# A norm limit taken as a minimum over pairs, with one reciprocal and VectorE reductions

## The chip, the cores and the metric

The kernel runs on one core of a Trainium2 chip. The metric is the device time in microseconds (us) of one execution; the median of three runs is 330.79 us. The engines are TensorE (PE in the profile; its weight loads are PEld), VectorE (DVE), ScalarE (ACT), GpSimd (POOL) and SyncE (SP, here only for transfers). Each has its own in-order queue, and the queues wait for each other by semaphores.

## The reference, cut to what matters

Two layers follow each other. The first is a recurrence over 8 chunks of 64 tokens (8 batches, width 128): each batch has a memory matrix M, and each chunk reads it and then updates it. The second is a mixture of 8 experts with the top 2 chosen per token. Both end in a layer norm.

```python
def step(M, chunk):                       # 8 steps, each needs the M of the one before
    ...                                   # eta, alpha, gate: one number per batch and chunk
    outputs = jnp.einsum('bci,boi->bco', chunk, M)
    err = value_gen(outputs).mean(axis=1) - jnp.einsum('boi,bi->bo', M, k_mean)
    M_new = alpha * M + eta * err[:, :, None] * k_mean[:, None, :]
    M_new = gate * M_new + (1.0 - gate) * M
    M_norm = jnp.sqrt(jnp.sum(M_new * M_new, axis=(-2, -1), keepdims=True))
    scale = jnp.minimum(MAX_NORM / (M_norm + 1e-06), 1.0)      # MAX_NORM = 30
    return (M_new * scale, outputs)
...
x = _layernorm(x + value_gen(outs))
...                                       # router: softmax of 8 logits, the two largest kept
h = gelu(jnp.einsum('nc,efc->enf', rn, w1), approximate=False)
out = jnp.einsum('enc,ne->nc', jnp.einsum('enf,ecf->enc', h, w2), comb)
x = _layernorm(x + out)
```

## The kernel before, in words

One chunk of all batches is a group g of 512 tokens; there are G = 8 groups. The expert layer of group p and the memory's step of group g = p + 1 run in one pass, interleaved by hand: each engine has a function `body(p, parity)` that lists its steps in order. Pass 0 is written out with the setup, passes 1 to 4 run in a loop of two turns with two passes each (their group number is a register), and passes 5 to 7 are written out (their group number is a constant). Pass p includes a memory update (`u`) only for p up to 5, the router of group p + 1 (`c`) for p up to 6.

The memory is kept unscaled (`mt`), with a factor per batch, `scale` (128 partitions x 8 batches, the same value in all partitions). At the start of a group VectorE multiplies the read of the memory by it (`scaled_outputs`, L955, two instructions into `ot`), forms `scale_d = decay * scale` (`decayed_scale`, L935), its reciprocal `scale_i` (`inverse_scale`, L939) and `err_scale = lrate * scale_i` (`error_scale`, L944). After the update, ScalarE squares the memory with a sum per partition (`norm_squares`, L581), TensorE sums over the partitions (`norm`, L1411), and then the norm's steps follow, VectorE's in the function `norm(step, g)`: NORM_IN copies the sum out of PSUM (L914); NORM_ROOT is GpSimd's, a power of 0.5 (`norm_root`, L425); NORM_MULT multiplies by `scale_d` (L918); NORM_ADD adds 1e-6 (L920); NORM_INV is the reciprocal (L922); NORM_MIN is times 30 and the minimum with 1 (L924); SCALE multiplies by `scale_d` into `scale` (L926). Each step waits for the one before by a semaphore (`norm_step`).

These steps are spread over VectorE's queue at the end of a pass. In a pass with all parts the order there is: NORM_IN, the weighing of experts 4 and 5 (`weigh`, L816), h_low(13), NORM_MULT, shift(2, p-1) (L850, a layer norm's offset), NORM_ADD, L_SCALED (L862, the logits out of PSUM), NORM_INV, L_LOGIT (L869, quarter), L_MAX (L871, lmax), `compare` (L890 beats, L891 ties), h_low(14), L_DOWN (L865), h_low(15), L_INV (L873), weigh(6), L_HALF (L876), NORM_MIN, L_EXP (L878), `rank_sum` (L896), SCALE, L_ESUM (L880), L_EINV (L882), `keep_two` (L902, kept), `routing` (L908, comb). The next pass begins with `scaled_outputs`. h_low(n) (L801) is the low part of a hidden block, a subtraction over 128x512; those of even n from 2 to 12 are GpSimd's (L407).

GpSimd's queue there is: power(2, p-1) (L394, the root that shift(2) needs), `norm_root`, h_low(12), y_add(4) (L402, an accumulation over 128x512), `lower_ties` (L430) and `ahead` (L435), which wait for ties, y_add(5), y_add(6), each waiting for the one before it, and of the next pass h_low(2) and `add_inputs` (L413), which waits for `ot`. TensorE's queue has, after the last expert's matmuls of the pass before: three first blocks of the experts, `turn_comb` (L1415, waits for comb), the fourth block, `hidden` (L1343, waits for `ot`), two more blocks and second matmuls, `value` (L1349), which VectorE's sum rt (L995) waits for, and later `turn_error` (L1367).

## Time and profile before

| | before |
|---|---|
| runs, us | 330.83, 330.79, 327.09; median 330.79 |
| profiled execution, us | 328.93, its span 326.9 |
| busy time in the span, us | PE 272.9, DVE 282.7, ACT 213.0, POOL 226.7 |
| instructions | 4800, of them DVE 709, POOL 186 |
| granted TensorE clock, mean | 0.953 |

The busy shares are means over the span. The profile's timeline shows for each instruction its start, its duration, the line, the operation, and what is written from what; in brackets stands the idle time of the engine before it and what ended that. A duration of VectorE or GpSimd contains what the instruction waits for once it has been issued; neighbouring instructions of an engine overlap by some 0.04 to 0.1 us, so an operation's cost in a row of others is a little less than its duration. Only the durations of one line at different places show what such an operation takes without a wait.

### The profile page before, as it was taken

How to read it: one execution, taken by the hardware profiler on the slowest of the kernel's cores; microseconds unless marked ns; L12 is line 12 of the kernel's file. 1: busy time of each engine (PE TensorE's matmuls, PEld its weight loads, DVE VectorE, ACT ScalarE, POOL GpSimd, SP SyncE). 2: the span in 40 equal slices, each digit the busy share in tenths (PEclk: the TensorE clock that was granted, in tenths of full speed). 3: DMA queues.
4: the chain of work that ended last, by engine and by line, in shares of the span. 5: the costliest groups of instructions: out<-in, count | busy, mean ns of one | idle time of the engine just before them, and what ended most of it. 6: DMA issues, size and time to landing. Idle time of an engine off the chain costs nothing.

```text
span 326.9 us, 4800 instructions
## 1 busy us (share of the span) xinstructions
PE 272.9 (83%) x1281; PEld 201.5 (62%) x1281; DVE 282.7 (86%) x709; ACT 213.0 (65%) x608; POOL 226.7 (69%) x186
## 2 busy tenths in 40 slices
PE   0877968899989698996989888996988979999950
PEld 0344836676757566683757656774757758678730
DVE  1899699899899978998699978999789987998893
ACT  2368668847686746954677736955587758688542
POOL 1541584997978766787587874878587887878861
PEclk9988599999999979998999979999899999989997
DMA  7940006000700061001700042000700033006000
GB/s 227 417 179 3 0 0 261 1 0 5 258 0 0 35 217 42 1 2 38 253 0 0 32 146 112 0 0 35 257 0 3 32 107 153 1 32 239 23 33 32
DMA packets 8756, 25.96 MB, mean 79 GB/s; under 512 B 1184, under 2 KB 2208, under 8 KB 8736
## 3 DMA queue, kind: packets, MB, share of 16 engines
q1 hardware_dynamic: 8304, 25.53, 21.7%
q10 hardware_dynamic: 432, 0.20, 0.2%
q8 instruction: 8, 0.13, 0.2%
q14 instruction: 12, 0.10, 0.1%
HBM read 23.49 MB, written 2.23 MB: 79 GB/s over the span
## 4 chain that ended last, share of the span: by engine, by line
DVE 34%; PE 29%; POOL 18%; issue 13%; ACT 4%; DMA 2%; POOLq 0%; SPq 0%; DVEq 0%; ACTq 0%
POOL acc L402 8%; PE hp L1437 4%; POOL h_lo L407 4%; DVE ln L850 4%; DVE h_lo L801 4%; PE hp L1439 4%; PE hp L1438 4%; PE ca L1343 3%; DVE ym L816 3%; POOL ln L394 3%; PE yp L1464 3%; POOL nrm L425 3%; PE yp L1457 2%; PE yp L1458 2%; DVE kept L902 2%
## 5 line engine op out<-in xcount | busy, mean ns | idle before, releaser
L560 ACT ACTIVATE h_hi<-hp 128x512 fp32r<-128x512 f32 x128 | 76.7, 599 | 50.1 <-PE hp L1439 26.5
L402 POOL TENSOR_TENSOR acc<-acc,ym 128x512 f32<-128x512 f32 x54 | 76.7, 1420 | 13.0 <-DVE ym L816 11.6
L566 ACT ACTIVATE h_full<-hp 128x512 f32<-128x512 f32 x128 | 77.3, 604 | 0.0
L407 POOL TENSOR_TENSOR h_lo<-h_full,h_hi 128x512 fp32r<-128x512 f32 x48 | 66.7, 1395 | 6.6 <-ACT h_full L566 6.0
L801 DVE TENSOR_TENSOR h_lo<-h_full,h_hi 128x512 fp32r<-128x512 f32 x80 | 67.1, 847 | 0.0
L1437 PE MATMUL hp<-x1t_hi,w_hi 128*128 128x512 f32 x128 | 58.9, 460 | 1.4 <-POOL w_lo L389 0.9
L394 POOL TENSOR_TENSOR ln<-ln,c_half 128x4 f32<-128x4 f32 x24 | 24.4, 1018 | 45.3 <-DVE ln L838 45.2
L1457 PE MATMUL yp<-h_hi,w_hi 128*128 128x512 f32 x128 | 54.9, 429 | 0.2 <-issue 0.2
L1439 PE MATMUL hp<-x1t_lo,w_hi 128*128 128x512 f32 x128 | 52.3, 409 | 0.0
L1438 PE MATMUL hp<-x1t_hi,w_lo 128*128 128x512 f32 x128 | 52.1, 407 | 0.0
L1458 PE MATMUL yp<-h_hi,w_lo 128*128 128x512 f32 x128 | 51.8, 404 | 0.0
L1464 PE MATMUL yp<-h_lo,w_hi 128*128 128x512 f32 x128 | 44.7, 433 | 7.1 <-DVE h_lo L801 7.1
L816 DVE TENSOR_TENSOR ym<-yp,combb 128x512 f32<-128x512 f32 x56 | 37.2, 672 | 2.2 <-PE yp L1464 2.1
L1464 PEld LDWEIGHTS yp<-h_lo,w_hi 128*128 128x128 f32 x128 | 22.8, 191 | 16.2 <-DVE h_lo L801 9.8
L1437 PEld LDWEIGHTS hp<-x1t_hi,w_hi 128*128 128x128 f32 x128 | 25.3, 198 | 11.1 <-issue 5.1
L1457 PEld LDWEIGHTS yp<-h_hi,w_hi 128*128 128x128 f32 x128 | 25.4, 198 | 7.5 <-DVE ym L816 1.4
L1438 PEld LDWEIGHTS hp<-x1t_hi,w_lo 128*128 128x128 f32 x128 | 25.2, 197 | 7.3 <-issue 2.8
L1439 PEld LDWEIGHTS hp<-x1t_lo,w_hi 128*128 128x128 f32 x128 | 25.0, 195 | 6.0
L1458 PEld LDWEIGHTS yp<-h_hi,w_lo 128*128 128x128 f32 x128 | 25.2, 197 | 5.3 <-issue 0.2
L413 POOL TENSOR_TENSOR ox<-ot,xt 128x512 f32<-128x512 f32 x8 | 16.7, 2084 | 7.4 <-DVE ot L955 7.4
L573 ACT ACTIVATE x<-ca,ln,ln 128x128 f32<-128x128 f32 x32 | 14.2, 453 | 9.0 <-DVE ln L850 9.0
L581 ACT ACTIVATE msq<-mt 128x128 f32<-128x128 f32 x56 | 16.6, 298 | 2.8 <-DVE mt L1050 2.8
(172 smaller groups left out, 520.0 us busy)
## 6 DMA issues: line engine op xcount, KB each, us to landing
combb<-comb_dram SPq DMA_DIRECT2D x32, 512.0 KB, 5.3
xt<-in_x_chan SPq DMA_DIRECT2D x4, 520.0 KB, 8.3
xtok<-in_x_tok SPq DMA_DIRECT2D x4, 512.0 KB, 7.6
out_dev<-xtok SPq DMA_DIRECT2D x7, 256.0 KB, 2.0
combb<-in_w1t SPq DMA_DIRECT2D x2, 512.0 KB, 11.2
combb<-in_w2t SPq DMA_DIRECT2D x2, 512.0 KB, 12.7
out_dev<-xtok SPq DMA_DIRECT2D x2, 128.0 KB, 1.7
cst<-in_consts SPq DMA_DIRECT2D x1, 169.0 KB, 5.2
```

The costliest lines, as they stand in the source:

```text
L402: pool.tensor_tensor(acc[parity][:], acc[parity][:], ym[:, (e - 1) % YM_RING, :], ALU.add).then_inc(y_added[(e - 1) // 2], 1)
L407: pool.tensor_tensor(h_lo[:, n % H_RING, :], h_full[:, n % FULL_RING, :], h_hi[:, n % H_RING, :].bitcast(F32), ALU.subtract).then_inc(h_lo ...
L560: act.activation(h_hi[:, n % H_RING, :], hp[n % H_BANKS][:], ACT.Gelu)
L566: act.activation(h_full[:, n % FULL_RING, :], hp[n % H_BANKS][:], ACT.Gelu).then_inc(h_full_set[n // FB], 1)
L801: dve.tensor_tensor(h_lo[:, n % H_RING, :], h_full[:, n % FULL_RING, :], h_hi[:, n % H_RING, :].bitcast(F32), ALU.subtract).then_inc(h_lo_ ...
L816: dve.tensor_tensor(dst, yp[e % Y_BANKS][:], combb[parity][:, e, :], ALU.mult).then_inc(y_weighted[e // 2], 1)
L1437: pe.matmul(hp[n % H_BANKS][:], w1_hi[:, e, part], x1t_hi[parity][:], start=True, stop=False)
L1438: pe.matmul(hp[n % H_BANKS][:], w1_lo[:, e, part], x1t_hi[parity][:], start=False, stop=False)
L1439: pe.matmul(hp[n % H_BANKS][:], w1_hi[:, e, part], x1t_lo[parity][:], start=False, stop=True).then_inc(w1_mm[e], 1)
L1457: pe.matmul(yp[e % Y_BANKS][:], w2_hi[:, e, k, :], h_hi[:, n % H_RING, :], start=(k == 0), stop=False)
L1458: pe.matmul(yp[e % Y_BANKS][:], w2_lo[:, e, k, :], h_hi[:, n % H_RING, :], start=False, stop=False)
L1464: last = pe.matmul(yp[e % Y_BANKS][:], w2_hi[:, e, k, :], h_lo[:, (FB * e + k) % H_RING, :], start=False, stop=(k == FB - 1))
```

## The change

The limit of the norm is computed in another order. With s = decayed scale and n = root of the sum of squares, the scale of the next group was min(30 / (n s + 1e-6), 1) s; it is now min(1 / (n/30 + 1e-6/(30 s)), s). ScalarE's squares carry the factor 1/30, so that the root is n/30. GpSimd's `norm_root` first multiplies the reciprocal of s by the constant 1e-6/30 into one half of a pair, `norm_guard[:, :, 1]`, and the root goes into the other half. VectorE then sums the pair (NORM_SUM, a tensor_reduce), takes one reciprocal into `limits[:, :, 0]` (NORM_INV), and takes the minimum over the pair with s, which `decayed_scale` has put into `limits[:, :, 1]` (SCALE, a tensor_reduce). NORM_MULT, NORM_ADD and NORM_MIN are gone. `decayed_scale` and `error_scale` become tensor_reduce with a product over a pair (decay and scale; rate and inverse). These pairs have a place for each group, so that `scaled_outputs`, SCALE and `inverse_scale` address them by the group number. `rate_th` takes the room of `r2`.

In VectorE's queue NORM_SUM has the place of NORM_MULT, NORM_INV and SCALE keep theirs, and the places of NORM_ADD and NORM_MIN are empty; in pass 0 the same holds with its own order. GpSimd's new product stands ahead of the root in `norm_root`, after a wait for `inverse_scale` of the same group.

```diff
-NORM_IN, NORM_ROOT, NORM_MULT, NORM_ADD, NORM_INV, NORM_MIN, SCALE = range(7)
-NORM_STEPS = 7
+NORM_IN, NORM_ROOT, NORM_SUM, NORM_INV, SCALE = range(5)
+NORM_STEPS = 5
...
-        rate_th = sb("rate_th", [P, TOK])
+        r2 = sb("r2", [P, TILES, D])
+        rate_th = r2[:].rearrange("p q c -> p (q c)")
...
-        decay = sb("decay", [P, G * B])
-        lrate = sb("lrate", [P, G * B])
+        decay_scale = sb("decay_scale", [P, G * B, 2])
+        lrate_inverse = sb("lrate_inverse", [P, G * B, 2])
+        decay, lrate = decay_scale[:, :, 0], lrate_inverse[:, :, 0]
...
+        c_guard = sb("c_guard", [P, B])
...
-        nrm = [sb(f"nrm{i}", [P, B]) for i in range(6)]
+        norm2, norm_sum = sb("norm2", [P, B]), sb("norm_sum", [P, B])
+        norm_guard = sb("norm_guard", [P, B, 2])
+        limits = sb("limits", [P, B, 2])
...
         def group(t, g):

-            return t[:, bass.ds(g * B, B)] if not isinstance(g, int) else t[:, g * B:(g + 1) * B]
+            return t[:, bass.ds(g * B, B), :] if not isinstance(g, int) else t[:, g * B:(g + 1) * B, :]
...
-            pool.memset(scale[:], 1.0).then_inc(const_set, 1)
-            pool.wait_ge(const_set, 6)
+            pool.memset(decay_scale[:, 0:B, 1], 1.0).then_inc(const_set, 1)
+            pool.memset(c_guard[:], 1e-6 / MAX_NORM).then_inc(const_set, 1)
+            pool.wait_ge(const_set, 7)
...
             def norm_root(g):
+                pool.wait_ge(si_set, g + 1)
+                pool.tensor_tensor(norm_guard[:, :, 1], group(lrate_inverse, g)[:, :, 1], c_guard[:], ALU.mult)
                 wait_event(pool, norm_step, NORM_IN, NORM_STEPS, g)
-                pool.tensor_tensor(nrm[1][:], nrm[0][:], c_root[:], ALU.pow).then_inc(norm_step[NORM_ROOT // 2], 1)
+                pool.tensor_tensor(norm_guard[:, :, 0], norm2[:], c_root[:], ALU.pow).then_inc(norm_step[NORM_ROOT // 2], 1)
...
-                    last = act.activation(msq[:, b, :], mt[:, b, :], ACT.Square, accum_out=mss[:, b:b + 1])
+                    last = act.activation(msq[:, b, :], mt[:, b, :], ACT.Square, scale=1.0 / MAX_NORM, accum_out=mss[:, b:b + 1])
...
                 if step == NORM_IN:
                     dve.wait_ge(ss_mm, g + 1)
-                    op = dve.tensor_copy(nrm[0][:], ss_ps)
+                    op = dve.tensor_copy(norm2[:], ss_ps)
                 else:
                     wait_event(dve, norm_step, step - 1, NORM_STEPS, g)
-                if step == NORM_MULT:
-                    op = dve.tensor_tensor(nrm[2][:], nrm[1][:], scale_d[:], ALU.mult)
-                elif step == NORM_ADD:
-                    op = dve.tensor_scalar(nrm[3][:], nrm[2][:], 1e-6, None, ALU.add)
+                if step == NORM_SUM:
+                    op = dve.tensor_reduce(norm_sum[:], norm_guard[:], AX_X, ALU.add)
                 elif step == NORM_INV:
-                    op = dve.reciprocal(nrm[4][:], nrm[3][:])
-                elif step == NORM_MIN:
-                    op = dve.tensor_scalar(nrm[5][:], nrm[4][:], MAX_NORM, 1.0, ALU.mult, ALU.min)
+                    op = dve.reciprocal(limits[:, :, 0], norm_sum[:])
                 elif step == SCALE:
-                    op = dve.tensor_tensor(scale[:], nrm[5][:], scale_d[:], ALU.mult)
+                    op = dve.tensor_reduce(group(decay_scale, g + 1)[:, :, 1], limits[:], AX_X, ALU.min)
                 op.then_inc(norm_step[step // 2], 1)
...
-                dve.tensor_tensor(scale_d[:], group(decay, g), scale[:], ALU.mult).then_inc(sd_set, 1)
+                dve.tensor_reduce(limits[:, :, 1], group(decay_scale, g), AX_X, ALU.mult).then_inc(sd_set, 1)
...
-                dve.reciprocal(scale_i[:], scale_d[:]).then_inc(si_set, 1)
+                dve.reciprocal(group(lrate_inverse, g)[:, :, 1], limits[:, :, 1]).then_inc(si_set, 1)
...
-                dve.tensor_tensor(err_scale[:], group(lrate, g), scale_i[:], ALU.mult).then_inc(es_set, 1)
+                dve.tensor_reduce(err_scale[:], group(lrate_inverse, g), AX_X, ALU.mult).then_inc(es_set, 1)
...
-                                             scale[:, part].unsqueeze(2).to_broadcast([P, HALF, AUG]), ALU.mult)
+                                             group(decay_scale, g)[:, part, 1].unsqueeze(2).to_broadcast([P, HALF, AUG]), ALU.mult)
...
                 if u:
-                    norm(NORM_MULT, g)
+                    norm(NORM_SUM, g)
                 shift(2, p - 1)
-                if u:
-                    norm(NORM_ADD, g)
                 if c:
                     logit(L_SCALED, g)
...
-                if u:
-                    norm(NORM_MIN, g)
                 if c:
                     logit(L_EXP, g)
                     rank_sum(g)
```

## Rows read from the trace of the kernel before

**Rows 1.** The page, chain that ended last, shares of the span by engine
```profile
DVE 34%; PE 29%; POOL 18%; issue 13%; ACT 4%; DMA 2%; POOLq 0%; SPq 0%; DVEq 0%; ACTq 0%
```

**Rows 2.** Timeline of TensorE: start us, duration us, line, operation, out<-in, [idle before <-releaser]
```profile
114.06 0.28 PE L1415 MATMUL small<-cst,comb 128*32 128x128 f32 x1 [2.61 <-DVE comb L908]
...
119.68 1.02 PE L1349 MATMUL cb<-hid,vw2h 128*128 128x512 f32 x2
...
128.71 0.28 PE L1367 MATMUL small<-cst,err_r 128*24 128x128 f32 x1 [1.31 <-DVE err_r L1022]
...
263.59 0.28 PE L1415 MATMUL small<-cst,comb 128*32 128x128 f32 x1 [2.52 <-DVE comb L908]
...
267.62 1.02 PE L1349 MATMUL cb<-hid,vw2h 128*128 128x512 f32 x2
```

**Rows 3.** Instructions that write the tile nrm: ns min/median/max, first and last start
```profile
L918 DVE TENSOR_TENSOR nrm<-nrm,scale_d x7: 157/1248/1255, 35.8 to 253.3; 128x8 f32<-128x8 f32 x7
```

**Rows 4.** Timeline of VectorE, pass p = 2
```profile
126.19 1.90 DVE L850 SCALAR_TENSOR_TENSOR ln<-ln,ln 128x4 f32<-128x4 f32 x1
...
141.02 1.25 DVE L918 TENSOR_TENSOR nrm<-nrm,scale_d 128x8 f32<-128x8 f32 x1 [0.27 <-POOL nrm L425]
142.20 0.15 DVE L850 SCALAR_TENSOR_TENSOR ln<-ln,ln 128x4 f32<-128x4 f32 x1
142.31 1.20 DVE L920 TENSOR_SCALAR nrm<-nrm 128x8 f32<-128x8 f32 x1
...
144.33 0.42 DVE L891 TENSOR_TENSOR ties<-quarter 128x256 f32<-128x256 f32 x1
...
147.25 1.03 DVE L924 TENSOR_SCALAR nrm<-nrm 128x8 f32<-128x8 f32 x1
...
148.65 1.03 DVE L926 TENSOR_TENSOR scale<-nrm,scale_d 128x8 f32<-128x8 f32 x1
...
149.91 1.02 DVE L902 SCALAR_TENSOR_TENSOR kept<-rank,exps 128x32 f32<-128x32 f32 x1
151.03 0.21 DVE L908 TENSOR_TENSOR comb<-kept,einv 128x32 f32<-128x32 f32 x1
```

**Rows 5.** Timeline of GpSimd, pass p = 2
```profile
139.35 1.64 POOL L425 TENSOR_TENSOR nrm<-nrm,c_root 128x8 f32<-128x8 f32 x1
140.95 1.31 POOL L407 TENSOR_TENSOR h_lo<-h_full,h_hi 128x512 fp32r<-128x512 f32 x1
142.21 1.27 POOL L402 TENSOR_TENSOR acc<-acc,ym 128x512 f32<-128x512 f32 x1
...
146.95 2.70 POOL L402 TENSOR_TENSOR acc<-acc,ym 128x512 f32<-128x512 f32 x2
```

**Rows 6.** Timeline of VectorE, pass p = 6, which has no norm
```profile
288.17 0.42 DVE L891 TENSOR_TENSOR ties<-quarter 128x256 f32<-128x256 f32 x1
...
291.67 0.18 DVE L880 TENSOR_REDUCE esum<-exps 128x4 f32<-128x32 f32 x1
...
291.97 0.18 DVE L902 SCALAR_TENSOR_TENSOR kept<-rank,exps 128x32 f32<-128x32 f32 x1
292.26 1.35 DVE L908 TENSOR_TENSOR comb<-kept,einv 128x32 f32<-128x32 f32 x1
```

**Rows 7.** Groups of GpSimd by form: out<-in xcount | busy us, mean ns | idle
```profile
L421 POOL TENSOR_TENSOR kcur<-krow,c_one 24x128 fp32r<-24x128 f32 x7 | 3.1, 448 | 0.0
```

**Rows 8.** Timeline of GpSimd, pass p = 6
```profile
290.80 2.73 POOL L402 TENSOR_TENSOR acc<-acc,ym 128x512 f32<-128x512 f32 x2
```

**Rows 9.** Windows: stretch, busy PE, PEld, DVE, ACT, POOL, granted clock, DMA
```profile
116.00:118.00 2.00, 2.00 (x5) 1.27 (x4) 1.47 (x4) 1.31 (x3) 1.34 (x1) 0.50 0.27 95
...
128.70:133.00 4.30, 4.29 (x17) 2.85 (x18) 4.30 (x6) 4.30 (x19) 3.58 (x3) 1.00 0.00 2
...
264.00:268.00 4.00, 4.00 (x16) 2.76 (x15) 3.39 (x7) 2.53 (x5) 3.36 (x2) 1.00 0.27 85
```

**Rows 10.** Timeline of VectorE, pass p = 0
```profile
74.39 1.17 DVE L924 TENSOR_SCALAR nrm<-nrm 128x8 f32<-128x8 f32 x1
```

More of the change, by code:

```diff
@@ L169, in build @@
         mss = sb("mss", [P, B])
-        scale = sb("scale", [P, B])
-        scale_d = sb("scale_d", [P, B])
-        scale_i = sb("scale_i", [P, B])
         err_scale = sb("err_scale", [P, B])
-        nrm = [sb(f"nrm{i}", [P, B]) for i in range(6)]
+        norm2, norm_sum = sb("norm2", [P, B]), sb("norm_sum", [P, B])
+        norm_guard = sb("norm_guard", [P, B, 2])
+        limits = sb("limits", [P, B, 2])
         ot = sb("ot", [P, B, AUG])
@@ L218, in build @@
         acc = [sb(f"acc{i}", [P, TOK]) for i in range(2)]
-        r2 = sb("r2", [P, TILES, D])
         def result(g):
@@ L528, in rates @@
                     act.wait_ge(lr_sum, i)
-                act.activation(rate_th[:], rate_ps[:], ACT.Tanh, scale=0.5, bias=lr_bias[:, 0:1]).then_inc(lr_tanh, 1)
+                act.activation(rate_th, rate_ps[:], ACT.Tanh, scale=0.5, bias=lr_bias[:, 0:1]).then_inc(lr_tanh, 1)
             def sum_rows(i):
@@ L730, in token_weights @@
                 part = slice(i * STAT_TILES, (i + 1) * STAT_TILES)
-                dve.wait_ge(const_set, 6)
+                dve.wait_ge(const_set, 7)
                 if i >= 2:
@@ L762, in sum_rates @@
                 dve.wait_ge(lr_tanh, i + 1)
-                dve.tensor_reduce(rate_sum[:], rate_th[:].rearrange("p (b c) -> p b c", c=CHUNK), AX_X, ALU.add).then_inc(lr_sum, 1)
+                dve.tensor_reduce(rate_sum[:], rate_th.rearrange("p (b c) -> p b c", c=CHUNK), AX_X, ALU.add).then_inc(lr_sum, 1)
             def mask_rates(i):
@@ L930, in decayed_scale @@
                 if isinstance(g, int) and g == 0:
-                    dve.wait_ge(const_set, 6)
+                    dve.wait_ge(const_set, 7)
                     dve.wait_ge(coef_set, 1)
@@ L949, in scaled_outputs @@
                 if isinstance(g, int) and g == 0:
-                    dve.wait_ge(const_set, 6)
+                    dve.wait_ge(const_set, 7)
                 else:
@@ L1109, in _ @@
             split_w2(2, 3)
-            norm(NORM_MULT, 0)
-            norm(NORM_ADD, 0)
+            norm(NORM_SUM, 0)
             logit(L_SCALED, 0)
@@ L1114, in _ @@
             logit(L_LOGIT, 0)
-            norm(NORM_MIN, 0)
             logit(L_MAX, 0)
@@ L1170, in _ @@
             logit(L_DOWN, 1)
-            norm(NORM_MULT, 1)
+            norm(NORM_SUM, 1)
             logit(L_INV, 1)
@@ L1182, in _ @@
             weigh(5, 0, 0)
-            norm(NORM_ADD, 1)
             norm(NORM_INV, 1)
-            norm(NORM_MIN, 1)
             h_low(14, 0)
```

## Prediction

> **What bounds the kernel now.** I read the page first. The chain that ended last is shared out over VectorE, TensorE and GpSimd [rows 1]; no engine is the bound alone, so an edit is worth what it takes out of the places where they wait for each other. I looked for such a place in the timeline of a steady pass of the expert loop. The passes p = 1 to 5 all end with the same tail, at 104 to 114, 141 to 151, 179 to 189, 216 to 226 and 253 to 263 us. In it VectorE hardly pauses from the norm's root to `comb` and `ot`, while TensorE has run out of work: its turn of `comb` starts after 2.61 us of idle time [rows 2]. What shortens VectorE's tail brings the next pass forward by as much, up to 2.6 us a pass.
>
> The tail is long because small operations wait. The product of the norm takes 157 ns at best and 1248 in the median [rows 3]. Laid beside GpSimd's timeline, each long one ends within 0.05 us of a GpSimd instruction: the product (141.02 to 142.27) with GpSimd's h_lo, the guard addition (142.31 to 143.51) with an accumulation, the minimum (to 148.28) with the first and the new scale (to 149.68) with the second of two more accumulations; `kept` (149.91 to 150.93) waits likewise [rows 4, 5]. These all read two SBUF inputs, or are a tensor_scalar from SBUF. Reductions don't wait: esum takes 0.18 us while an accumulation runs [rows 6, 8]. The Trainium skill ("SBUF — State Buffer", section "Who interferes with whom") says that a VectorE instruction with two SBUF inputs or in a two-port mode and a GpSimd instruction that reads SBUF exclude each other for a whole instruction, and that tensor_reduce never contends; these rows agree.
>
> **The change, part by part.** Four waiting operations of each norm go: the product and the addition become one reduction (NORM_SUM), the minimum and the last product another (SCALE). In the tail of p = 2 they took 1.25 + 1.20 + 1.03 + 1.03 = 4.5 us [rows 4]; with two reductions at 0.18, as esum [rows 6], the naive gain would be 4.1 us a tail. I don't take it, because such a wait belongs to GpSimd's instruction and passes to the next VectorE operation of the waiting kind. So I walk this tail again.
>
> *GpSimd's guard.* norm_root gets a 128x8 product ahead of the root, on the engine that the tail waits for. `kcur`, 128 elements a lane, takes 0.45 us [rows 7], an accumulation of 512 takes 1.27 [rows 5]: 2.1 ns per element and 0.18 fixed, an estimate of 0.2 us. Bounds: nothing, if it fits in ahead of the root's input; 1.64, the root itself, which has the same shape [rows 5]. I take 0.2, as it is a product like `kcur`. The root and GpSimd's h_lo and accumulation behind it end 0.2 later: h_lo near 142.45, the accumulation at 143.7.
>
> *First half.* NORM_SUM runs at once (0.18). Behind it stands shift(2, p-1), a two-input operation of 0.15 that before slipped in between two GpSimd instructions [rows 4, 5]. It now does the waiting, to 142.45. Logits, reciprocal, quarter and lmax are free of waits and end near 143.0. Then `beats` has two SBUF inputs and should wait for the accumulation until 143.7. With 0.3 us each for `beats` and `ties` (0.42 less their overlap), `ties` ends near 144.3 where it ended at 144.75 [rows 4]: 0.45 gained out of 2.4.
>
> *Second half.* Here the trace holds its own experiment: pass p = 6 has the router but no norm. From the end of `ties` to the end of `comb` it takes 288.59 to 293.61 = 5.02 us [rows 6], against 144.75 to 151.24 = 6.49 in p = 2 [rows 4]. In p = 6 `kept` comes as the first of two accumulations ends, runs unhindered (0.18), and `comb` waits for the second (1.35) [rows 6, 8]. The changed tail has one more reduction, SCALE, some 0.12 us from start to start, but `comb` waits for the same accumulation either way. So this half gains 1.5, and a tail 0.45 + 1.5 = 1.9 us. Five tails: 9.5.
>
> *The clock.* After its 2.6 us of idle time TensorE's granted clock is 0.50 (1.2 GHz) over part of the next work behind p = 1 to 4; behind p = 5, after 2.52 us, it stays at 1.00 (2.4 GHz) [rows 2, 9]. From the turn of `comb` to the value matmul L1349, for which the sum rt waits, it is 114.06 to 119.68 = 5.62 us in the slow case and 263.59 to 267.62 = 4.03 in the other [rows 2]. The stall of 1.31 us that ends at 128.71 is followed by a clock of 1.00 [rows 2, 9]. With 1.9 us off, 0.7 of idle time is left, well under 1.31, so I expect the four falls to go: 4 x 1.6 = 6.4 us. Bounds: 0 and 6.4.
>
> *The rest.* Group 1's norm ends in p = 0: its minimum takes 1.17 us [rows 10], but the h_lo behind it is of the waiting kind and inherits most of that; I take 0.3 (0 to 1.4). Group 0's I take at 0 (0 to 1): TensorE reaches its scaled outputs late, in order behind the first expert's blocks. `decayed_scale` and `error_scale` cost as reductions what they cost where they didn't wait. The pairs make some addresses in the loop register-computed (`ot`, SCALE, the inverse): I take 0.3 against the change in all, since most of it is done while the engine is still busy; without that cover it would be some tenths a pass. The square's factor, one more memset and the room shared by `rate_th` and `r2` are free: the first is inside an activation, the second under the input loads, and the third's uses lie far apart.
>
> Sum: 9.5 + 6.4 + 0.3 - 0.3 = 15.9 us. The profiled execution took 328.93 (span 326.9), which gives 313; the median of the runs shown is 330.79, which gives 315. I predict 314. The Trainium skill ("VectorE: DVE Perf Modes", section "Rules for kernel authors") calls tensor_reduce VectorE's slowest operation, to be restructured away on a hot path, which speaks against the change: by it each converted operation loses. At this size the rows give 0.18 against 0.16 us; four conversions in each of five tails would cost 0.4, and the sum would be 15.5.
>
> **Rivals.**
> - *The gap is missed.* `kept` must arrive before the second accumulation takes hold; in p = 6 it came at 291.97 for an end near 292.1 [rows 6, 8], and SCALE brings it 0.12 later. If it misses, it and then `comb` wait: 1.2 more, a tail gains 0.7, some 2 us of idle time stay and with them some falls of the clock: 3.5 to 10 us off, 320 to 326. For it: a margin of about 0.1 us. Against: GpSimd waits for its own first sum before the second, which leaves a gap. Chance 0.12.
> - *shift loses its turn* to the accumulation: `ties` ends 0.2 later than before, a tail gains 1.3, and the clock recovers: 6.4 + 6.4 off, 317. For it: the other shift, at 126.19, sits through 1.90 us [rows 4]. Against: at this spot the product got in. Chance 0.1.
> - *`beats` doesn't wait*, as no row shows it beside a reading GpSimd instruction: 0.65 more per tail, 311. Chance 0.1.
> - *Slower: the guard is dear.* It delays root, h_lo and accumulation one for one, so a tail loses once the guard takes over 0.2 + 1.9 = 2.1 us. Its operands are every second element; if that doubled the root's 1.64 to 3.3, five tails and group 1 would lose 1.2 each and the clock nothing: 338. Against: `kcur` at 0.45. Chance 0.04.
> - *The reductions don't help*, since pairs or minima wait too: 0 to 2 us off, about 330. Against: esum beside an accumulation [rows 6, 8]. Chance 0.04.
>
> **How the numbers follow.** The forecast has 0.6; its own range, with guard and clock at their nearer bounds, is 311 to 320. Leaving out the slower and the unhelped case and half of the missed gap, the range is 309 to 324. Two per cent, about what can be told from no change, is 6.6 us, so faster means under 324.2: 0.6 + 0.1 + 0.1 + half of 0.12 = 0.86, of which I keep 0.84; same 0.12; slower 0.04.
>
> **What would show it.** Right: NORM_SUM and SCALE near 0.2 us; shift(2) and `beats` now long; `kept` short and `comb` near 1.3; TensorE idle 0.7 before the turn of `comb` in place of 2.6; granted clock 1.00 behind p = 1 to 4; a guard of 0.2. Wrong: `kept` still at 1 us (gap missed), new falls of the clock elsewhere, or a guard near 1.6.

## The result, and the profile after

The changed kernel takes 315.3 us (median of 4 runs, 313.7 to 319.94), the kernel before 330.81 beside it (327.09 to 332.54). The ratio is 0.9551 with the interval [0.9441, 0.966]: faster. The forecast was 314. The profiled execution takes 315.31 us for a span of 313.1, against 328.93 for 326.9 before: 13.8 us of span have gone. Ratios leave out disturbed executions, so a ratio below need not be the quotient of the two medians.

From the page of the changed kernel, the busy time of the engines and the chain that ended last (shares of the span):

```profile
span 313.1 us, 4812 instructions
...
PE 267.7 (85%) x1281; PEld 198.2 (63%) x1281; DVE 274.4 (88%) x695; ACT 214.0 (68%) x608; POOL 226.4 (72%) x194
...
DVE 36%; PE 28%; POOL 15%; issue 13%; ACT 4%; DMA 2%; POOLq 0%; SPq 0%; DVEq 0%; ACTq 0%
```

VectorE lost 14 instructions and GpSimd gained 8, seven products for the guard and one memset. The chain is still shared among the same three engines [rows 1]; no engine took over. So the time is in the hand-overs again. The tail of p = 2 in VectorE's timeline (start, duration in us, engine, line, operation, out<-in, idle time before and what ended it):

```profile
136.06 0.67 DVE L804 TENSOR_TENSOR h_lo<-h_full,h_hi 128x512 fp32r<-128x512 f32 x1
137.17 0.17 DVE L921 TENSOR_REDUCE norm_sum<-norm_guard 128x8 f32<-128x16 f32 x1 [0.44 <-POOL norm_guard L428]
137.26 1.15 DVE L853 SCALAR_TENSOR_TENSOR ln<-ln,ln 128x4 f32<-128x4 f32 x1
...
138.90 1.00 DVE L893 TENSOR_TENSOR beats<-quarter 128x256 f32<-128x256 f32 x1
139.82 0.41 DVE L894 TENSOR_TENSOR ties<-quarter 128x256 f32<-128x256 f32 x1
...
143.32 0.16 DVE L925 TENSOR_REDUCE decay_scale<-limits 128x16 f32 x1
143.40 0.18 DVE L883 TENSOR_REDUCE esum<-exps 128x4 f32<-128x32 f32 x1
...
143.70 0.18 DVE L905 SCALAR_TENSOR_TENSOR kept<-rank,exps 128x32 f32<-128x32 f32 x1
143.98 1.25 DVE L911 TENSOR_TENSOR comb<-kept,einv 128x32 f32<-128x32 f32 x1
145.13 0.41 DVE L954 TENSOR_TENSOR ot<-ca,decay_scale 128x260 f32<-128x260 f32 x1
```

GpSimd's timeline over the same stretch, same columns:

```profile
135.34 0.20 POOL L426 TENSOR_TENSOR norm_guard<-lrate_inverse,c_guard 128x8 f32<-128x8 f32 x1
135.50 1.64 POOL L428 TENSOR_TENSOR norm_guard<-norm,c_root 128x8 f32<-128x8 f32 x1
137.10 1.29 POOL L408 TENSOR_TENSOR h_lo<-h_full,h_hi 128x512 fp32r<-128x512 f32 x1
138.35 1.27 POOL L403 TENSOR_TENSOR acc<-acc,ym 128x512 f32<-128x512 f32 x1
...
142.45 2.71 POOL L403 TENSOR_TENSOR acc<-acc,ym 128x512 f32<-128x512 f32 x2
145.23 1.29 POOL L408 TENSOR_TENSOR h_lo<-h_full,h_hi 128x512 fp32r<-128x512 f32 x1
146.47 1.75 POOL L414 TENSOR_TENSOR ox<-ot,xt 128x512 f32<-128x512 f32 x1
```

NORM_SUM (0.17) and SCALE (0.16) run at once. The shift behind NORM_SUM ends at 138.41, with GpSimd's h_lo (138.39); `beats` takes 1.00 where its twin `ties` takes 0.41; `kept` finds the gap between the two accumulations (0.18, where it took 1.02 before [rows 4]); and `comb` ends with the second accumulation (145.23 and 145.16). The Trainium skill ("SBUF — State Buffer", section "Who interferes with whom") lets only instructions with two SBUF inputs or in a two-port mode wait like this, never a tensor_reduce; the trace agrees, with the same NORM_SUM at 0.17 us here and at 1.23 us as a two-input addition in the run e1_sum_tt below. But not every GpSimd instruction holds VectorE up here: h_lo at 136.06 reads two SBUF inputs and takes 0.67 us while GpSimd's root runs (135.50 to 137.14), and 0.67 to 0.68 beside the root of every tail in both traces. For the root, then, the rule as the prediction quotes it, that the two exclude each other, does not hold.

Now the stretch behind `comb`. VectorE:

```profile
146.08 2.69 DVE L804 TENSOR_TENSOR h_lo<-h_full,h_hi 128x512 fp32r<-128x512 f32 x2
...
149.30 0.67 DVE L984 SCALAR_TENSOR_TENSOR hid<-th,ca 128x512 f32<-128x512 f32 x1
...
151.23 0.68 DVE L994 TENSOR_TENSOR rt<-cb,ox 128x512 f32<-128x512 f32 x1
```

TensorE, in its timeline, with the value matmul L1340 (L1349 before):

```profile
145.29 0.28 PE L1406 MATMUL small<-cst,comb 128*32 128x128 f32 x1 [0.62 <-DVE comb L911]
...
150.03 1.13 PE L1340 MATMUL cb<-hid,vw2h 128*128 128x512 f32 x2 [0.52 <-DVE hid L984]
```

And the windows view (stretch and length in us; busy time of PE, PEld, DVE, ACT, POOL; granted clock; DMA share; GB/s):

```profile
101.00:105.00 4.00, 4.00 (x16) 3.42 (x17) 3.53 (x10) 1.26 (x4) 4.00 (x4) 0.58 0.00 0
109.00:113.00 4.00, 4.00 (x19) 3.03 (x17) 3.37 (x11) 3.34 (x7) 2.25 (x3) 1.00 0.00 1
144.00:148.00 4.00, 3.38 (x14) 2.11 (x13) 4.00 (x7) 2.84 (x6) 3.93 (x3) 1.00 0.02 4
```

TensorE's idle time before the turn of `comb` is 0.62 us instead of 2.6 [rows 2] (0.58 to 0.65 in p = 2 to 5; in p = 1 TensorE itself comes 0.82 us after `comb`), and its clock behind p = 1 to 4 stays at 1.00, the 2.4 GHz level [rows 9]. But from the turn to the value matmul it is now 150.03 - 145.29 = 4.74 us, not the 4.03 of the pass without a fall [rows 2]: TensorE waits for `hid`, and `hid` stands behind two h_lo that together take 2.69 us.

In the kernel before, the same pair took 1.27 us. Its hand-over in pass p = 5, VectorE's timeline:

```profile
264.31 1.27 DVE L801 TENSOR_TENSOR h_lo<-h_full,h_hi 128x512 fp32r<-128x512 f32 x2
```

and GpSimd's:

```profile
259.24 2.71 POOL L402 TENSOR_TENSOR acc<-acc,ym 128x512 f32<-128x512 f32 x2
261.91 1.27 POOL L407 TENSOR_TENSOR h_lo<-h_full,h_hi 128x512 fp32r<-128x512 f32 x1
264.27 2.48 POOL L413 TENSOR_TENSOR ox<-ot,xt 128x512 f32<-128x512 f32 x1 [1.10 <-DVE ot L955]
```

There GpSimd was done with its h_lo at 263.18, before `comb` ended at 263.54, and sat idle for 1.10 us until `ot` was written. That was its lead over VectorE. A tail 2.15 us shorter used it up: now GpSimd's h_lo starts only as `comb` ends, its `ox` comes right behind, and VectorE's two h_lo wait for both (to 146.5 and 148.2).

All of the 13.8 us, from the same intervals in both traces (`comb` of p = 6 is the last; rt and the root count from their starts, `comb` and `ties` to or from their ends; a minus is time saved):

| stretch | before, us | after, us | sum |
|---|---|---|---|
| start to the end of `comb` of p = 0 | 72.63 | 71.99 | -0.64 |
| end of `comb` of p = 0 to rt (group 1's norm) | 10.70 | 10.42 | -0.28 |
| root to the end of `ties`, p = 1 to 5 | 5.39 to 5.40 | 4.72 to 4.73 | -3.3 |
| end of `ties` to the end of `comb`, p = 1 to 5 | 6.50 to 6.51 | 5.00 to 5.02 | -7.5 |
| rt to root, behind p = 0 to 4 | 18.60 to 18.78 | 18.57 to 18.75 | +0.2 |
| `comb` to rt, behind p = 1 to 4 | 6.73, 7.26, 6.73, 6.80 | 6.19, 6.00, 5.97, 5.94 | -3.4 |
| `comb` to rt, behind p = 5 | 5.15 | 5.99 | +0.84 |
| end of `comb` of p = 6 to the end of the span | 33.3 | 33.6 | +0.3 |

The stretch left out, from rt behind p = 5 to the end of `comb` of p = 6, takes 24.9 us in both.

### The profile page after: what moved, and what is told of

It reads as the page before. It is cut to its first block, busy times and chain, and to the rows that moved or that the text cites. A ratio compares the mean times of both kernels' runs of the same rounds, so it can differ in the third digit from the quotient of the medians.

```text
span 313.1 us, 4812 instructions
## 1 busy us (share of the span) xinstructions
PE 267.7 (85%) x1281; PEld 198.2 (63%) x1281; DVE 274.4 (88%) x695; ACT 214.0 (68%) x608; POOL 226.4 (72%) x194
## 4 chain that ended last, share of the span: by engine, by line
DVE 36%; PE 28%; POOL 15%; issue 13%; ACT 4%; DMA 2%; POOLq 0%; SPq 0%; DVEq 0%; ACTq 0%
POOL acc L403 7%; DVE h_lo L804 7%; DVE ln L853 5%; DVE ym L819 4%; PE hp L1428 4%; POOL h_lo L408 3%; PE hp L1430 3%; PE hp L1429 3%; PE yp L1455 3%; PE cb L1340 2%; PE yp L1448 2%; PE yp L1449 2%; POOL norm_guard L428 2%; DMA xt<-in_x_chan 2%; POOL ln L395 2%
## 5 line engine op out<-in xcount | busy, mean ns | idle before, releaser
L403 POOL TENSOR_TENSOR acc<-acc,ym 128x512 f32<-128x512 f32 x54 | 79.5, 1472 | 12.3 <-DVE ym L819 10.9
L804 DVE TENSOR_TENSOR h_lo<-h_full,h_hi 128x512 fp32r<-128x512 f32 x80 | 74.7, 942 | 0.0
L408 POOL TENSOR_TENSOR h_lo<-h_full,h_hi 128x512 fp32r<-128x512 f32 x48 | 67.7, 1416 | 7.1 <-ACT h_full L569 6.2
L1428 PE MATMUL hp<-x1t_hi,w_hi 128*128 128x512 f32 x128 | 56.9, 445 | 1.7 <-POOL w_lo L390 0.9
L1448 PE MATMUL yp<-h_hi,w_hi 128*128 128x512 f32 x128 | 53.5, 418 | 0.2 <-issue 0.2
L1429 PE MATMUL hp<-x1t_hi,w_lo 128*128 128x512 f32 x128 | 51.3, 401 | 0.0
L1430 PE MATMUL hp<-x1t_lo,w_hi 128*128 128x512 f32 x128 | 51.3, 401 | 0.0
L1449 PE MATMUL yp<-h_hi,w_lo 128*128 128x512 f32 x128 | 50.9, 397 | 0.0
L1448 PEld LDWEIGHTS yp<-h_hi,w_hi 128*128 128x128 f32 x128 | 24.4, 191 | 6.9 <-DVE ym L819 1.4
L853 DVE SCALAR_TENSOR_TENSOR ln<-ln,ln 128x4 f32<-128x4 f32 x16 | 18.5, 1154 | 1.1 <-POOL ln L395 1.1
```

The costliest lines, as they stand in the source:

```text
L403: pool.tensor_tensor(acc[parity][:], acc[parity][:], ym[:, (e - 1) % YM_RING, :], ALU.add).then_inc(y_added[(e - 1) // 2], 1)
L408: pool.tensor_tensor(h_lo[:, n % H_RING, :], h_full[:, n % FULL_RING, :], h_hi[:, n % H_RING, :].bitcast(F32), ALU.subtract).then_inc(h_lo ...
L804: dve.tensor_tensor(h_lo[:, n % H_RING, :], h_full[:, n % FULL_RING, :], h_hi[:, n % H_RING, :].bitcast(F32), ALU.subtract).then_inc(h_lo_ ...
L1428: pe.matmul(hp[n % H_BANKS][:], w1_hi[:, e, part], x1t_hi[parity][:], start=True, stop=False)
L1429: pe.matmul(hp[n % H_BANKS][:], w1_lo[:, e, part], x1t_hi[parity][:], start=False, stop=False)
L1430: pe.matmul(hp[n % H_BANKS][:], w1_hi[:, e, part], x1t_lo[parity][:], start=False, stop=True).then_inc(w1_mm[e], 1)
```

## Experiments

Account A is the prediction's: a short operation that reads two inputs waits until GpSimd's present instruction ends, a reduction doesn't, and what no longer waits hands its wait to the next one that does. The letters of its rivals are those of the expectations. Every kernel ran beside the kernel before on the same chip.

**Is it the kind of instruction, and does the wait pass on?** The first run turns one reduction of the changed kernel back into a two-input operation, at the spot where a waiting operation stands right behind it; the second does the same at the spot where nothing behind it had waited.

```diff
-                    op = dve.tensor_reduce(norm_sum[:], norm_guard[:], AX_X, ALU.add)
+                    op = dve.tensor_tensor(norm_sum[:], norm_guard[:, :, 0], norm_guard[:, :, 1], ALU.add)
```

> The changed kernel with NORM_SUM as a tensor_tensor again, the rest as changed. Theory A (a wait of VectorE belongs to GpSimd's instruction and passes to the next operation of the waiting kind): NORM_SUM now waits some 1.2 us for GpSimd's h_lo and shift(2), which waits there in the changed kernel, slips in behind it; ties ends at the same place, so the time stays at 315 within 1.5 us. Theory B (each waiting operation costs its own wait): five tails get 1.1 us longer, 320 to 321.

Measured 316.8 us (316.22 to 319.83), ratio 0.9575 [0.9482, 0.9668]. VectorE's timeline of e1_sum_tt, p = 2:

```profile
135.72 1.23 DVE L921 TENSOR_TENSOR norm_sum<-norm_guard 128x8 f32<-128x8 f32 x1 [0.44 <-POOL norm_guard L428]
136.88 0.15 DVE L853 SCALAR_TENSOR_TENSOR ln<-ln,ln 128x4 f32<-128x4 f32 x1
...
137.52 0.93 DVE L893 TENSOR_TENSOR beats<-quarter 128x256 f32<-128x256 f32 x1
```

The addition waits 1.23 us, and the shift behind it drops from 1.15 to 0.15. Root to the end of `ties` is 4.73 to 4.74 us in the passes p = 2 to 5, as with the reduction. In p = 1 the shift did not get in behind the addition: it waited 1.29 us for the accumulation, and the stretch is 5.38 us, as long as before the change. So the wait belongs to GpSimd's instruction, and NORM_SUM as a reduction, by itself, gains nothing in four tails of five and 0.65 us in the fifth. A holds; B had 320 to 321.

```diff
-                    op = dve.tensor_reduce(group(decay_scale, g + 1)[:, :, 1], limits[:], AX_X, ALU.min)
+                    op = dve.tensor_tensor(group(decay_scale, g + 1)[:, :, 1], limits[:, :, 0], limits[:, :, 1], ALU.min)
```

> The changed kernel with SCALE as a tensor_tensor minimum, the rest as changed. Theory A: SCALE waits only about 0.4 us for the first of the last two accumulations, but kept then comes after the second has begun and waits for it, and comb waits for the next pass's h_lo on GpSimd: ties to comb goes from 5.0 to about 6.2 us, TensorE's idle time before the turn of comb to 1.8; five tails cost 6 us, less what the later ox gives back (up to 0.8 a pass), plus falls of the clock if 1.8 us is enough for them: 318 to 324. Theory B: only SCALE's own wait counts, 0.4 us in each of five tails: 317.

Measured 319.95 us (319.54 to 326.23), ratio 0.9654 [0.9575, 0.9734]. VectorE's timeline of e2_scale_tt, p = 3:

```profile
183.81 0.45 DVE L925 TENSOR_TENSOR decay_scale<-limits 128x8 f32 x1
...
184.49 1.22 DVE L905 SCALAR_TENSOR_TENSOR kept<-rank,exps 128x32 f32<-128x32 f32 x1
185.81 1.22 DVE L911 TENSOR_TENSOR comb<-kept,einv 128x32 f32<-128x32 f32 x1
```

SCALE itself waits little, but `kept` now comes too late for the gap, waits 1.22 us, and so does `comb`. The end of `ties` to the end of `comb` is 6.32 us or a little more in four tails of five (5.01 in the changed kernel). A holds; B had 317. Here the conversion is worth 1.3 us a tail, and the large share of the second half's 1.5 hangs on that one gap. By a rule of the Trainium skill ("VectorE: DVE Perf Modes", section "Rules for kernel authors"), tensor_reduce is VectorE's slowest operation and is to be restructured away; here doing so took 1.3 us more in those tails.

**What does a fall of the clock cost?** In e2_scale_tt TensorE again stood idle before the turn of `comb`, and its clock fell behind some passes and not behind others. TensorE's timeline of e2_scale_tt, turn and value matmul of p = 3 and of p = 4:

```profile
187.09 0.28 PE L1406 MATMUL small<-cst,comb 128*32 128x128 f32 x1 [1.95 <-DVE comb L911]
...
192.68 1.02 PE L1340 MATMUL cb<-hid,vw2h 128*128 128x512 f32 x2
...
223.63 0.28 PE L1406 MATMUL small<-cst,comb 128*32 128x128 f32 x1 [1.96 <-DVE comb L911]
...
227.63 1.02 PE L1340 MATMUL cb<-hid,vw2h 128*128 128x512 f32 x2
```

5.59 us against 4.00 within one execution, with a granted clock of 0.72 over 187 to 193 us and of 1.00 over 223.5 to 228; p = 5 and p = 1 repeat the pair with 5.60 and 4.02. A fall is worth 1.6 us where nothing else takes its place, the size that the prediction had taken from the kernel before. `comb` to rt is 6.71 with a fall and 5.11 to 5.13 without. In these four passes GpSimd stood idle for 0.8 to 0.9 us ahead of its `ox`. In p = 2 it did not, VectorE's h_lo waited as in the changed kernel, and the turn to the value matmul took 5.50 us at a clock of 1.00: the time behind `comb` hangs on GpSimd's lead as well as on the clock.

The third run went at the falls from the side of the kernel before: TensorE gets work for its idle time, and VectorE's queue stays as it is. The block first(3), which gets the count as an argument, is computed four times over.

```diff
-                first(3, p, parity)
+                first(3, p, parity, 4)
```

> The kernel before with TensorE's fourth block of each pass (first(3), ahead of the turn of comb) computed four times over into the same place, some 2.1 us of extra matmuls in the 2.6 us in which TensorE is idle; VectorE's tail is as before. Theory A: the granted clock stays at 1.00 behind p = 1 to 4, and the turn of comb to the value matmul goes from 5.6 to about 4.0 us: 4 x 1.6 us less, 324.5. Rival C (the falling clock is hidden, the change's gain is all VectorE's): 331, unchanged, with the clock at 1.00.

Measured 333.19 us (328.19 to 339.9), ratio 1.0116 [1.0027, 1.0205]. Windows of e3_fill:

```profile
104.00:108.00 4.00, 4.00 (x16) 3.32 (x16) 3.73 (x8) 1.09 (x2) 3.74 (x3) 0.57 0.02 4
...
151.00:154.00 3.00, 3.00 (x15) 2.35 (x14) 1.98 (x8) 1.34 (x3) 2.03 (x2) 1.00 0.00 0
```

The stretch from the turn to the value matmul is 4.00 to 4.03 us in every pass, as A said. But the turn itself now comes 1.8 us after `comb` in three passes of five and 4.1 in a fourth, since the filling work takes longer than the gap, and falls show up at other places of the pass. VectorE's tail did not keep its length either: in three passes the end of `ties` to the end of `comb` is 5.7 us, not 6.5. The falls behind `comb` are gone and the time with them isn't. A's 324.5 did not come, and C's 331 came with a later turn, so this run is inconclusive on the price.

**What does the guard cost?** The guard is made a constant, so GpSimd's product goes; the kernel leaves out the division of the guard by the decayed scale.

```diff
-                pool.wait_ge(si_set, g + 1)
-                pool.tensor_tensor(norm_guard[:, :, 1], group(lrate_inverse, g)[:, :, 1], c_guard[:], ALU.mult)
```

> The changed kernel without GpSimd's product ahead of the root: the guard's half of the pair is set once to 1e-6/30, so the guard isn't divided by the decayed scale (that part of the computation is left out). Theory A (the first half of the tail is GpSimd's chain of root, h_lo and accumulation): root, h_lo, accumulation and the end of beats come 0.16 us earlier in each of five tails, 314.3, about 1 us less. Rival D (VectorE sets the tail, the guard is hidden): no change, 315.3, and the tail from NORM_IN to comb as long as with it.

Measured 321.85 us (316.09 to 324.28), ratio 0.9593 [0.9469, 0.9716]. Rt to root is 18.42 us instead of 18.58, so the product costs 0.16. No gain in the total can be seen: in two tails of the profiled execution `kept` missed the gap and took 1.26 and 1.28 us, the clock lay at 0.52 from 209 to 219 us, and `comb` to rt took 7.17 us behind p = 1 and 7.66 behind p = 4.

**Does the new algebra matter, or only the kind of instruction?** All seven old steps stay in their old order, but each one that waited becomes a tensor_reduce over a pair; GpSimd has no product.

```diff
-                if step == NORM_SUM:
-                    op = dve.tensor_reduce(norm_sum[:], norm_guard[:], AX_X, ALU.add)
+                if step == NORM_MULT:
+                    op = dve.tensor_reduce(norm_one[:, :, 0], trio[:, :, 0:2], AX_X, ALU.mult)
+                elif step == NORM_ADD:
+                    op = dve.tensor_reduce(norm_sum[:], norm_one[:], AX_X, ALU.add)
...
+                elif step == NORM_MIN:
+                    op = dve.tensor_reduce(trio[:, :, 2], limits[:], AX_X, ALU.min)
                 elif step == SCALE:
-                    op = dve.tensor_reduce(group(decay_scale, g + 1)[:, :, 1], limits[:], AX_X, ALU.min)
+                    op = dve.tensor_reduce(group(decay_scale, g + 1)[:, :, 1], trio[:, :, 1:3], AX_X, ALU.mult)
```

> One part alone: the old order of the limit (root times decayed scale, plus guard, reciprocal, minimum with 1, times decayed scale: five steps behind the root), every step a reduction over a pair or a reciprocal, and no product on GpSimd. Theory A (what counts is that no step waits for GpSimd, not how many there are): the first half is hidden behind GpSimd's h_lo and accumulation as with two steps; in the second half the minimum adds 0.12 us ahead of kept, which then comes at the edge of the gap between the last two accumulations. If it still gets in, 314 to 316, the same as the changed kernel; if it misses, up to 1.3 us a tail, 316 to 321. Rival E (the smaller count of steps is the gain): two more steps and the waits they had, half the gain or more is lost, 322 or above.

> The changed kernel once more, on the chip of the three runs beside it. All theories: 313 to 317 us; tails with ties to comb at 5.0 us, comb to rt at 6.0 us.

Measured 319.41 us (315.71 to 320.81), ratio 0.9734 [0.9585, 0.9884]; the changed kernel on the same chip 315.17 (312.36 to 320.53), 0.9563 [0.941, 0.9717]. The intervals overlap, though their middles, 2.7 and 4.4% off the kernel before, are not the same. E, with 322 or above, falls. In the trace the halves of the tail are the changed kernel's: root to the end of `ties` 4.72 to 4.73 us, the end of `ties` to the end of `comb` 5.00 in three tails, 5.28 and 5.29 in the two where `kept` missed the gap. VectorE's timeline of e6_pairs_old_algebra, p = 2, one of these two:

```profile
142.49 1.25 DVE L905 SCALAR_TENSOR_TENSOR kept<-rank,exps 128x32 f32<-128x32 f32 x1
143.84 0.22 DVE L911 TENSOR_TENSOR comb<-kept,einv 128x32 f32<-128x32 f32 x1
```

and GpSimd's:

```profile
140.97 2.71 POOL L405 TENSOR_TENSOR acc<-acc,ym 128x512 f32<-128x512 f32 x2
145.51 2.52 POOL L410 TENSOR_TENSOR h_lo<-h_full,h_hi 128x512 fp32r<-128x512 f32 x1 [1.82 <-ACT h_full L569]
```

Missing the gap costs 0.28 us here, because only `kept` waits: GpSimd's next h_lo stood 1.82 us for its input, so `comb` found GpSimd idle. In e2_scale_tt, where `comb` waited too, the miss cost 1.3. What shortened the tail is the kind of instruction; the shorter formula by itself is not needed for that. Where the total is longer, the trace has one place besides the missed gap: behind p = 1 and p = 4 `comb` to rt is 7.16 us at a granted clock of 1.00, since one more h_lo ahead of rt waits (1.70 us, at 113.40 in p = 1). Whether the formula is worth a few tenths a pass, these times don't tell.

**What sets rt now?** h_low(1) is moved behind weigh(7) and the silu, so that `hid` has one h_lo less in front.

```diff
                 h_low(0, p)
-                h_low(1, p)
                 weigh(7, p - 1, 1 - parity)
                 if c:
                     silus(g)
+                h_low(1, p)
```

> The changed kernel with h_low(1) moved behind weigh(7) and the silu on VectorE. Theory F (the recovered clock's gain is half given back because h_low(0) and h_low(1), ahead of the silu, now wait for GpSimd's ox, which comes at once behind its h_lo): hid comes earlier, comb to rt goes from 6.0 to about 5.15 us in passes 2 to 6, 0.8 x 5 = 4 us less, 311. Rival G (comb to rt is set by TensorE's order, the long h_low(1) is hidden): comb to rt stays at 6.0, 315.

Measured 315.66 us (313.54 to 317.38), ratio 0.9654 [0.9529, 0.978]. VectorE's timeline of e7_hlow1, p = 2:

```profile
147.01 0.69 DVE L984 SCALAR_TENSOR_TENSOR hid<-th,ca 128x512 f32<-128x512 f32 x1 [0.22 <-ACT th L589]
...
148.33 1.65 DVE L804 TENSOR_TENSOR h_lo<-h_full,h_hi 128x512 fp32r<-128x512 f32 x1
...
150.50 0.67 DVE L994 TENSOR_TENSOR rt<-cb,ox 128x512 f32<-128x512 f32 x1
```

`hid` is early and the value matmul comes 4.0 us after the turn. Yet `comb` to rt stays at 6.06 to 6.13 in p = 2 to 4: h_low(3), ahead of rt in VectorE's queue, now meets GpSimd's next h_lo (148.03 to 149.43) and takes 1.65 us. The wait has passed on once more. F, which had 311, falls; G's number holds, but by this route. Behind p = 0 the same move makes `comb` to rt longer, 11.49 us instead of 10.42.

On top of that, GpSimd's guard becomes a function of its own and goes ahead of power(1, g), where it is off the norm's path (in pass 0 likewise).

```diff
+                if u:
+                    guard(g)
                 if c:
                     power(1, g)
```

> As e7_hlow1, and GpSimd's guard product put ahead of power(1, g), where GpSimd waits about 1 us for VectorE. Theory A: the root starts 0.16 us earlier in five tails, about 0.8 us less than e7_hlow1. Rival D: the same as e7_hlow1.

Measured 316.92 us (314.01 to 319.61), ratio 0.9624 [0.9465, 0.9782]. Rt to root is 18.42 (18.58 without), the passes from p = 2 on 34.23 to 34.34 us (34.38 to 34.45 in three of e7_hlow1): the guard is off the path for 0.15 a pass, which the times can't show. In the trace the gain of the passes is lost ahead of them: from the first `comb` to that of p = 1 it takes 64.96 us, the changed kernel 63.88.

Then h_low(3) goes behind rt too and h_low(5) behind the statistics that follow it; h_low(1) stays behind `hid`:

```diff
-                h_low(3, p)
                 if u:
                     silu_sums(g)
                 if c:
                     memory_residual(g)
-                h_low(5, p)
+                h_low(3, p)
...
                     row_variance(0, g)
+                h_low(5, p)
                 weigh(0, p, parity)
```

> The changed kernel with VectorE's order after ot made h_low(0), weigh(7), silu, h_low(1), inverse, silu sums, rt, h_low(3), the statistics of r, h_low(5), and the guard early as in e8. Theory F2 (the wait that ate half of the clock's gain passes from h_low(1) to h_low(3), which still stands ahead of rt; only with both behind does rt follow TensorE): comb to rt 5.1 to 5.4 us in passes without a fall of the clock, where the changed kernel has 6.0; passes of 33.5 us, 309 to 312. Rival G (some other chain, the silu or ox itself, sets rt): comb to rt stays near 6.0, 314 to 316.

Measured 317.85 us (313.89 to 320.68), ratio 0.9655 [0.9553, 0.9756]. VectorE's timeline of e9_rt_first, p = 2 (its lines stand six further down):

```profile
155.02 0.69 DVE L1000 TENSOR_TENSOR rt<-cb,ox 128x512 f32<-128x512 f32 x1 [0.59 <-PE cb L1345]
```

Now rt waits for TensorE alone, and `comb` to rt is 5.11 to 5.17 us in four passes, the 5.15 of the kernel before without a fall. This settles where the rest of the clock's gain had gone: h_lo ahead of `hid` and rt cost 0.8 us a pass. Rt to root grew by 0.4 behind p = 1 to 3, and the passes p = 2 to 4 are 33.84 to 34.12 us. The total shows none of it: from the first `comb` to that of p = 1 it takes 66.25 us instead of 63.88, with the clock at 0.50 over 95.9 to 99.3 us, and p = 5 takes 35.51, with the clock at 0.51 over 232.4 to 235.9.

The last step takes GpSimd's accumulation away from `beats`, by moving y_add(4) behind lower_ties:

```diff
-                y_add(4, p, parity)
                 if c:
                     lower_ties(g)
                     ahead(g)
+                y_add(4, p, parity)
```

> As e9_rt_first, and GpSimd's y_add(4) moved behind lower_ties and ahead. Theory A (beats waits for that accumulation behind h_lo): beats runs at about 0.42 as the root's h_lo ends, root to the end of ties goes from 4.73 to about 4.1 us, ties to comb stays at 5.0; 0.6 us less in each of five tails, 306 to 309. Rival H (the accumulation's time is only moved to where kept and comb wait for it): ties to comb gets longer by as much, no change against e9_rt_first.

Measured 313.75 us (312.88 to 316.27), ratio 0.9635 [0.9558, 0.9713]. VectorE's timeline of e10_add4_later, p = 3:

```profile
172.73 0.42 DVE L899 TENSOR_TENSOR beats<-quarter 128x256 f32<-128x256 f32 x1
```

and GpSimd's:

```profile
175.69 4.17 POOL L403 TENSOR_TENSOR acc<-acc,ym 128x512 f32<-128x512 f32 x3
179.82 1.75 POOL L408 TENSOR_TENSOR h_lo<-h_full,h_hi 128x512 fp32r<-128x512 f32 x1
181.53 1.30 POOL L414 TENSOR_TENSOR ox<-ot,xt 128x512 f32<-128x512 f32 x1
```

`beats` takes 0.42, root to the end of `ties` 4.15 us instead of 4.73. But the accumulation now makes three in a row, GpSimd's h_lo and `ox` start later still behind `comb`, and rt to root grows to 19.64 us, from 18.6 in the changed kernel and 18.97 in e9_rt_first. The passes p = 3 to 5 take 34.3 us, no less than in e9_rt_first: GpSimd's work was only put later. A's 306 to 309 didn't come; H, which had the end of `ties` to the end of `comb` longer, falls too, as that stayed at 5.03.

A last pair on one chip, the changed kernel and e10_add4_later again:

> The changed kernel beside e10 on one chip, in more rounds. All theories: 312 to 317 us where no fall of the clock lies in its loop's critical parts.

> e10 again (guard early, h_low(1), h_low(3) and h_low(5) behind what rt needs, y_add(4) behind ahead), beside the changed kernel. Theory I (its passes of 34.3 us against 34.45 and its shorter tail are mostly paid for by a longer way from rt to the root): within 1 % of the changed kernel. Rival J (the rearrangement is a gain that scatter hid): 1.5 to 3 us faster than the changed kernel, 310 to 313.

Measured 319.22 (314.94 to 322.8), ratio 0.9639 [0.9569, 0.9709], and 319.65 (312.48 to 322.27), without a ratio. By these times they can't be told apart, as I said; the lowest, 314.94 and 312.48, leave J open. No version here clearly beats the changed kernel.

## Why the forecast came out, and the terms that were wrong

- **Waits pass on; the naive 4.1 us a tail is refused.** Right. Five tails went from 11.9 to 9.74 us, 2.15 each, or 2.0 once the guard's 0.16 is taken off, against 1.9 forecast. The shift (1.15) and `beats` (1.00) took the waits over, as walked; e1_sum_tt shows it by giving the wait back.
- **First half, 0.45.** It gained 0.66 less the guard's 0.16 = 0.5.
- **Second half, 1.5.** It gained 1.49. The pass p = 6 was a true copy of what the tail would become, and e2_scale_tt shows that the gap for `kept` carries it.
- **The guard, 0.2.** 0.204 in the trace, 0.16 on the path (e4_no_guard).
- **The clock.** This is the step that failed, as the prediction put it: "so I expect the four falls to go: 4 x 1.6 = 6.4 us". The falls behind p = 1 to 4 did go, the idle time left was about the 0.7 forecast (0.62), and the price of a fall was right (1.6 in e2_scale_tt). That the shorter idle time is what removed them is not shown by itself. But the stretch gave back 3.4 us behind p = 1 to 4 and lost 0.84 behind p = 5: 2.6 us net instead of 6.4. Of the 3.4, 0.45 is not the clock's: at the loop's turn, behind p = 2, VectorE stood idle that long ahead of `ot` in the kernel before, and in the changed one it doesn't. The 4.03 us after the turn were taken from a pass in which GpSimd had a lead of 1.10 us; the shorter tail spent that lead. VectorE's h_lo ahead of `hid` and rt then wait for GpSimd, and e7_hlow1 and e9_rt_first show it: with h_low(1) behind `hid` and h_low(3) behind rt, `comb` to rt is 5.11 to 5.17. The rule that the prediction applied inside the tail, follow the wait to the next operation, was not applied one step beyond it.
- **The rest.** Group 1's norm gave 0.28 (0.3 forecast). The 0.64 ahead of p = 0 is a second term that was wrong: the prediction had `decayed_scale` cost as a reduction "what they cost where they didn't wait", and so put it at nothing, but in the setup, ahead of the first `comb`, it did wait, and the reduction doesn't. VectorE's timeline before and after:

```profile
42.48 0.70 DVE L935 TENSOR_TENSOR scale_d<-decay,scale 128x8 f32<-128x8 f32 x1
```

```profile
42.52 0.15 DVE L934 TENSOR_REDUCE limits<-decay_scale 128x8 f32<-128x16 f32 x1
```

  In both traces the `ties` ahead of it end at 41.3 us; from there to the end of `comb` it takes 6.22 us before and 5.54 after. No run has this conversion alone. The register addresses show no cost: in p = 1 to 5 `ot` starts as `comb` ends (145.13 for an end of 145.23). The +0.3 at the end was not followed up.

In sum, the profiled span is 13.8 us shorter where 15.9 were forecast: the 3.8 us too much for the clock were partly made up by 1.1 in the tails with the way to them (10.6 for 9.5) and by 0.6 ahead of them (0.92 for 0.3); the end lost the 0.3 that the registers were given. The medians lie 15.5 apart, nearer to the forecast than its steps are; that is luck, within what the runs scatter (313.7 to 319.94).

Of the rivals, the missed gap never occurred in the changed kernel's profiled tails (`kept` 0.17 to 0.18 in the five here and the ten of after_again and after_side), though it occurred in some of the experiments, at 0.28 us where GpSimd then had nothing ready and at 1.3 us where it had. The shift kept its turn (1.13 to 1.16 us in all five tails); in p = 1 of e1_sum_tt it lost it. "`beats` doesn't wait" is refuted by 1.00 us, the dear guard by 0.20, and "the reductions don't help" by 0.17 and 0.16. Of the signs of being wrong one came, a new fall elsewhere: the clock is 0.58 over 101 to 105 us. It cost next to nothing: from `comb` of p = 0 to that of p = 1 it takes 38.75 us, and 38.74 in after_side, whose trace has no fall there.

Open: what places the falls. They moved about the pass in nearly every experiment, and in e4_no_guard and e9_rt_first they lie on stretches that grew longer. Part of the scatter of the totals lies ahead of all passes: the first `comb` ends at 44.09 us in after_again, with a granted clock of 0.91 over 30 to 48 us, at 46.86 in the changed kernel's first trace, with 0.81, and at 50.22 in e4_no_guard, with 0.62. From there on the three traces of the changed kernel take 266.1 to 266.4 us and no experiment takes clearly less (e8_guard_early 266.2, the others 266.7 or more). What made rt to root longer in e9_rt_first was not tried out.

## What to carry to other kernels

A wait for GpSimd's instruction is a place in its queue, not a property of the VectorE operation that shows it: to convert one operation is worth only what the next waiting one doesn't take over, so walk the queue until an operation ends that something else needs, and walk on past it. A pass of the same kernel that lacks the disputed part is the best price list, provided that the other engines stand as far ahead there as they will after the change. When one engine's tail is shortened, read first how much idle time the engine beside it has at the hand-over; that is where the gain ends.

## What was not expected of the hardware

- The same idle time before the turn is not always followed by a fall: 1.95 to 1.96 us in four passes of e2_scale_tt, with 5.59 and 5.60 us behind two of them and 4.00 and 4.02 behind the others. And a fall can come without a long stop: in the changed kernel the granted clock is 0.58 over 101 to 105 us, after a pause of 0.75 us and twelve matmuls of 8 columns.
- Missing the gap between two GpSimd instructions cost 0.28 us in one kernel and 1.3 us in another: the price lies in whether GpSimd's next instruction is ready when the late operation is done.
- The changed kernel's median was 315.3, 315.17 and 319.22 us in three comparisons, a spread of 1.3%, while its three traces, from 310.2 to 313.4 us long, agree within 0.3 us from the first `comb` on. A change worth some tenths per pass has to be read in its stretch.
- GpSimd's root, a power of 1.64 us over 128x8, doesn't hold up VectorE's h_lo (0.67 to 0.68 us beside it in every tail); its sums and differences over 128x512 do.
